# Group-wise loads and stores, later statistics and unsplit x in the last quarter of a group-norm plus 2-D DCT kernel

### What does this kernel compute?

```python
# x: (16, 256, 128, 128) float32
def _gn(v, G=32, eps=1e-5):
    B_, C_, H_, W_ = v.shape
    g = v.reshape(B_, G, C_ // G, H_, W_)
    m = jnp.mean(g, axis=(2, 3, 4), keepdims=True)
    s = jnp.var(g, axis=(2, 3, 4), keepdims=True)
    return ((g - m) / jnp.sqrt(s + eps)).reshape(v.shape)

# dct_filter(n)[v, j] = cos(pi * (0.5 + j) * v / n) / sqrt(n) * (sqrt(2) if v != 0 else 1)
y = jnp.einsum('bchw,vw->bchv', _gn(x), dct_filter(128))
out = x + jnp.einsum('bchv,kh->bckv', y, dct_filter(128))
```

### Which lines change?

Loads and stores go one group at a time (512 KB) instead of two. A load is issued once the group is at most 4 groups ahead of the statistics of the step that is three behind the store just issued, instead of as soon as the ring has room. Batches: the last 16 groups make four batches of 4 instead of two of 8. A batch's chain runs in 4 steps instead of 7 and starts 7 steps ahead of the batch (4 where the batch has no split x) instead of 10; statistics follow it, instead of being 18 steps ahead. Stage 1 of the last 16 groups takes x in fp32 throughout; 13 of them had a split x with GpSimd's subtraction.

```diff
@@
-SINGLE_LOADS = 4
@@ STAGE1
     "FPFPPFPFPFPPFPFP"
-    "FPPPFPPPFPPPPPPP"
+    "FFFFFFFFFFFFFFFF"
 )
@@
-SIZES = (4, 4) + (8,) * 7
+SIZES = (4, 4, 8, 8, 8, 8, 8, 4, 4, 4, 4)
 STARTS = tuple(sum(SIZES[:m]) for m in range(len(SIZES)))
-CHAIN_AHEAD = 10
 FIRST_CHAINS = (-4, 0, 4, 9)
+CHAIN_AHEAD = 7
+CHAIN_AHEAD_UNSPLIT = 4
@@
-LATER_PLACES = ((0, 99), (2, 1), (2, 1), (2, 2), (2, 2), (2, 99), (2, 99), (4, 1), (4, 2), (6, 1))
+LATER_PLACES = ((0, 99), (1, 1), (1, 1), (1, 2), (1, 2), (1, 3), (1, 3), (2, 1), (2, 2), (3, 1))
@@
-TOTAL_PLACES = (2, 4)
+TOTAL_PLACES = (1, 2)
@@
-ROOT_PLACE = 6
+ROOT_PLACE = 3
@@
-RATES_PLACE = 7
+RATES_PLACE = 5
@@
-STATS_LEAD = 18
-FIRST_STATS = {
-    -4: 4, -3: 6, -2: 10, -1: 10, 0: 10, 1: 10, 2: 14, 3: 15, 4: 16, 5: 16, 6: 19, 7: 23, 8: 24, 9: 24,
-    10: 27, 11: 27, 12: 31, 13: 32, 14: 32,
-}
+FIRST_STATS = {-4: 4, -3: 6, -2: 10, -1: 10, 0: 10, 1: 10, 2: 14, 3: 15, 4: 16, 5: 16, 6: 19, 7: 23, 8: 24, 9: 24}
+
+LOAD_MARGIN = 4
@@
+def chain_first(m):
+
+    if m < len(FIRST_CHAINS):
+        return FIRST_CHAINS[m]
+    unsplit = set(STAGE1[STARTS[m]:STARTS[m] + SIZES[m]]) == {FULL}
+    return STARTS[m] - (CHAIN_AHEAD_UNSPLIT if unsplit else CHAIN_AHEAD)
+
+
+def stats_until(step):
 
     if step < FIRST_STEP:
         return 0
-    return min(FIRST_STATS.get(step, step + STATS_LEAD), groups)
+    if step in FIRST_STATS:
+        return FIRST_STATS[step]
+    for m in range(len(FIRST_CHAINS), len(SIZES)):
+        if step <= chain_first(m):
+            ahead = chain_first(m) - step
+            steps = chain_first(m) - chain_first(m - 1)
+            return STARTS[m] + SIZES[m] - SIZES[m] * ahead // steps
+    return sum(SIZES)
@@ def arrival
-            if g < SINGLE_LOADS:
-                return first_loaded[g], 16
-            s = g % RING
-            return loaded[s // PAIR], (g // RING + (1 if s >= SINGLE_LOADS else 0)) * 16
+            return loaded[g % RING], (g // RING + 1) * 16
@@ sync engine
+            def loads_until(g):
+
+                return min(stats_until(g + STAGE2_LAG + 1) + LOAD_MARGIN, g + RING - 1, groups)
@@
-            for g in range(1, SINGLE_LOADS):
-                load_part(g, 0, IMAGES, first_loaded[g])
-            for g in range(SINGLE_LOADS, RING, PAIR):
-                load(g)
-            for g in range(PAIR - 1, groups - PAIR, PAIR):
-                store(g)
-
-                following = g + 1 - 2 * PAIR + RING
-                if RING <= following < groups:
-                    load(following)
-            store_part(groups - 2, 0, IMAGES)
+            load_part(0, IMAGES // 2, IMAGES // 2, loaded[0])
+            for g in range(1, loads_until(0)):
+                load_part(g, 0, IMAGES, loaded[g])
+            for g in range(groups - 1):
+                store_part(g, 0, IMAGES)
+                for following in range(loads_until(g), loads_until(g + 1)):
+                    load_part(following, 0, IMAGES, loaded[following % RING])
             store_part(groups - 1, 0, IMAGES // 2)
             store_part(groups - 1, IMAGES // 2, IMAGES // 2)
```

More of the change, by code:

```diff
@@ L122, in dct_rows @@
     return (f * np.where(v != 0, np.sqrt(np.float32(2.0)), np.float32(1.0))).astype(np.float32)
-def stats_until(step, groups):
+def chain_first(m):
[4 more added lines that the diff above has]
+def stats_until(step):
     if step < FIRST_STEP:
         return 0
-    return min(FIRST_STATS.get(step, step + STATS_LEAD), groups)
+    if step in FIRST_STATS:
[6 more added lines that the diff above has]
+    return sum(SIZES)
 def build(nc, x, dct_t, out):
@@ L135, in build @@
     assert all(STAGE2[g] != FULL or STAGE1[g] == FULL for g in range(groups))
-    assert groups % PAIR == RING % PAIR == SINGLE_LOADS % PAIR == 0
+    assert groups % PAIR == RING % PAIR == 0
     batch_of = [m for m in range(len(SIZES)) for _ in range(SIZES[m])]
-    pairs_in = x.rearrange("b (q c) h w -> (b q) h c w", c=PAIR * IMAGES)
-    pairs_out = out.rearrange("b (q c) h w -> (b q) h c w", c=PAIR * IMAGES)
+    groups_in = x.rearrange("b (q c) h w -> (b q) h c w", c=IMAGES)
+    groups_out = out.rearrange("b (q c) h w -> (b q) h c w", c=IMAGES)
     dc_of_ones = float(dct_rows(P)[0].astype(np.float64).sum() ** 2)
@@ L199, in build @@
         deviation_ps = totals_ps[:, 3 * groups:3 * groups + max(SIZES) * PARTS]
-        first_loaded = [sem(f"first_loaded{i}") for i in range(SINGLE_LOADS)]
         first_half_loaded = sem("first_half_loaded")
-        loaded = [sem(f"loaded{i}") for i in range(RING // PAIR)]
-        stored = [sem(f"stored{i}") for i in range(RING // PAIR)]
+        loaded = [sem(f"loaded{i}") for i in range(RING)]
+        stored = [sem(f"stored{i}") for i in range(RING)]
         dct_loaded = sem("dct_loaded")
@@ L265, in t_bank_read @@
             return t_copied, BANKS * g + bank + 1
-        def chain_first(m):
-            return FIRST_CHAINS[m] if m < len(FIRST_CHAINS) else STARTS[m] - CHAIN_AHEAD
         def chain_place(m, step):
@@ L310, in _, with load_part @@
         def _(sp):
-            def load(g):
-                s = g % RING // PAIR
+            def load_part(g, first, images, signal):
                 if inside(g - RING):
-                    sp.wait_ge(stored[s], g // RING * 16)
+                    sp.wait_ge(stored[g % RING], g // RING * 16)
                 sp.dma_start(
[L317 to L325, removed]
-                ).then_inc(signal, 16)
[L328 to L335, removed]
+                    x_ring[:, g % RING, first * P:(first + images) * P].rearrange("p (i w) -> p i w", w=P),
+                    groups_in[g][:, first:first + images, :],
+                ).then_inc(signal, 16)
             def store_part(g, first, images):
-                s, i = g % RING // PAIR, g % PAIR * IMAGES + first
                 if first + images < IMAGES:
@@ L345, in store_part @@
                 sp.dma_start(
-                    pairs_out[g // PAIR][:, i:i + images, :],
+                    groups_out[g][:, first:first + images, :],
                     x_ring[:, g % RING, first * P:(first + images) * P].rearrange("p (i w) -> p i w", w=P),
-                ).then_inc(stored[s], 16)
+                ).then_inc(stored[g % RING], 16)
+            def loads_until(g):
+                return min(stats_until(g + STAGE2_LAG + 1) + LOAD_MARGIN, g + RING - 1, groups)
             sp.dma_start(dct[:, :], dct_t).then_inc(dct_loaded, 16)
             load_part(0, 0, IMAGES // 2, first_half_loaded)
-            load_part(0, IMAGES // 2, IMAGES // 2, first_loaded[0])
-            for g in range(1, SINGLE_LOADS):
-                load_part(g, 0, IMAGES, first_loaded[g])
-            for g in range(SINGLE_LOADS, RING, PAIR):
-                load(g)
-            for g in range(PAIR - 1, groups - PAIR, PAIR):
-                store(g)
-                following = g + 1 - 2 * PAIR + RING
-                if RING <= following < groups:
-                    load(following)
-            store_part(groups - 2, 0, IMAGES)
+            load_part(0, IMAGES // 2, IMAGES // 2, loaded[0])
[5 more added lines that the diff above has]
+                    load_part(following, 0, IMAGES, loaded[following % RING])
             store_part(groups - 1, 0, IMAGES // 2)
             store_part(groups - 1, IMAGES // 2, IMAGES // 2)
-            for s in range(RING // PAIR):
-                stores = len(range(s, groups // PAIR, RING // PAIR))
-                sp.wait_ge(stored[s], (stores + (2 if s == (groups // PAIR - 1) % (RING // PAIR) else 0)) * 16)
+            for s in range(RING):
+                stores = len(range(s, groups, RING))
+                sp.wait_ge(stored[s], (stores + (1 if s == (groups - 1) % RING else 0)) * 16)
         @block.vector
@@ L498, in step @@
                     chains(g, place := place + 1)
-                for ahead in range(stats_until(g - 1, groups), stats_until(g, groups)):
+                for ahead in range(stats_until(g - 1), stats_until(g)):
                     for bank in range(BANKS if ahead not in BY_SCALAR else 0):
```

### What does the profiler show before the change?

How to read it: one execution, slowest core, us unless ns; L and a number is a source line. 1 busy time by engine, 2 the same in 40 slices (tenths; PEclk the granted TensorE clock), 3 DMA queues, 4 the chain that set the end, 5 groups by cost and what they waited for, 6 DMA issues and landing times.

```text
span 258.9 us, 7040 instructions; the slowest of 8 cores (252.8 to 258.9 us)
## 1 busy us (share of the span) xinstructions
PE 212.0 (82%) x2836; PEld 206.9 (80%) x2836; DVE 199.8 (77%) x335; ACT 183.2 (71%) x277; POOL 157.0 (61%) x169
## 2 busy tenths in 40 slices
PE   6648885999950989996989969869999999798970
PEld 6548884999950989896989869769999999797860
DVE  1548759999733879987988897689999987775890
ACT  3204782676990289985998879958899999899610
POOL 0002651276995066894879777767789777969500
PEclk9858799999996599997999999979999999999995
DMA  5999899999999999999999999999999967454588
GB/s 156 232 254 273 230 257 252 281 284 276 176 296 305 306 300 295 287 300 273 321 292 267 320 304 302 297 311 306 298 309 335 276 182 204 137 172 137 168 238 237
DMA packets 86272, 67.62 MB, mean 261 GB/s; under 512 B 1120, under 2 KB 70880, under 8 KB 86240
## 3 DMA queue, kind: packets, MB, share of 16 engines
q1 hardware_dynamic: 86240, 67.18, 93.2%
HBM read 33.62 MB, written 33.55 MB: 259 GB/s over the span
## 4 chain that ended last, share of the span: by engine, by line
DMA 34%; DVE 16%; ACT 13%; PE 13%; issue 10%; SPq 8%; POOL 2%; DVEq 0%; ACTq 0%; POOLq 0%
DMA x_ring<-x_dram 22%; DMA out_dram<-x_ring 12%; DVE x_ring L475 6%; DVE part_stats L377 6%; SPq L316 6%; ACT th L546 5%; PE t_ps L717 4%; ACT xh L559 3%; ACT x_full L565 3%; DVE tl L452 2%; SPq L323 2%; PE y_ps L696 2%; PE y_ps L698 2%; PE y_ps L697 2%; ACT t_full L548 2%
## 5 line engine op out<-in xcount | busy, mean ns | idle before, releaser
L377 DVE BATCH_NORM_STATS2 part_stats<-x_ring 128x6 f32<-128x512 f32 x124 | 79.0, 680 | 30.5 <-DMA x_ring<-x_dram 30.5
L696 PE MATMUL y_ps<-dh,th 128*128 128x128 f16 x464 | 83.6, 223 | 11.8 <-DVE x_ring L475 10.3
L698 PE MATMUL y_ps<-dh,tl 128*128 128x128 f16 x464 | 83.6, 223 | 0.0
L697 PE MATMUL y_ps<-dl,th 128*128 128x128 f16 x464 | 83.6, 223 | 0.0
L630 POOL TENSOR_TENSOR xl<-x_full,xh 128x1024 f16<-128x1024 f32 x34 | 72.5, 2133 | 18.3 <-ACT x_full L565 18.3
L623 POOL TENSOR_TENSOR tl<-t_full,th 128x1024 f16<-128x1024 f32 x31 | 66.1, 2134 | 23.6 <-ACT t_full L548 23.6
L475 DVE SCALAR_TENSOR_TENSOR x_ring<-y_ps,undo,x_ring 128x1024 f32<-128x1024 f32 (+1 forms) x59 | 73.7, 1254 | 6.9 <-PE y_ps L698 6.4
L717 PE MATMUL t_ps<-dct,x_ring 128*128 128x128 f32 x480 | 67.2, 294 | 13.3 <-DVE tl L452 9.1
L717 PEld LDWEIGHTS t_ps<-dct,x_ring 128*128 128x128 f32 x480 | 61.5, 205 | 15.0 <-issue 11.2
L696 PEld LDWEIGHTS y_ps<-dh,th 128*128 128x128 f16 x464 | 47.5, 102 | 12.2 <-issue 10.6
L546 ACT ACTIVATE th<-t_ps,inverse 128x512 f16<-128x512 f32 x48 | 32.9, 692 | 28.2 <-PE t_ps L717 25.6
(11 more groups left out here) (48 smaller groups left out, 177.4 us busy)
## 6 DMA issues: line engine op xcount, KB each, us to landing
out_dram<-x_ring SPq DMA_DIRECT2D x31, 1024.0 KB, 9.9
x_ring<-x_dram SPq DMA_DIRECT2D x3, 512.0 KB, 8.8
x_ring<-x_dram SPq DMA_DIRECT2D x2, 256.0 KB, 4.0
out_dram<-x_ring SPq DMA_DIRECT2D x1, 512.0 KB, 5.8
out_dram<-x_ring SPq DMA_DIRECT2D x2, 256.0 KB, 5.2
x_ring<-x_dram SPq DMA_DIRECT2D x30, 0.5 KB, 11.2
dct<-dct_dram SPq DMA_DIRECT2D x1, 64.0 KB, 2.1
```

The lines of the kernel that those rows point to most:

```text
L377: nc.vector.bn_stats(into[:, bank, :], x_ring[:, g % RING, bank * BANK:(bank + 1) * BANK]).then_inc(bn_done, 1)
L696: nc.tensor.matmul(into, high, dh[:, :], start=first, stop=False, skip_group_check=True)
L697: nc.tensor.matmul(into, high, dl[:, :], start=False, stop=False, skip_group_check=True)
L698: return nc.tensor.matmul(into, low, dh[:, :], start=False, stop=True, skip_group_check=True)
```

### How long did it take before?

| what | value |
|---|---|
| time, median of 3 runs | 261.14 us (259.47 to 262.09) |
| profiled execution, its own time | 261.31 us |
| its span (slowest core) | 258.9 us (cores: 252.8 to 258.9) |
| PE busy | 212.0 us (82%) |
| VectorE (DVE) busy | 199.8 us (77%) |
| ScalarE (ACT) busy | 183.2 us (71%) |
| GpSimd (POOL) busy | 157.0 us (61%) |
| DMA | 67.62 MB, mean 261 GB/s |

### Faster or slower?

The edit cost 9.0% of the run time.

The changed kernel takes 287.48 us (median of 4 runs, 283.56 to 294.03) against 260.72 us (median of 4 by now): the ratio is 1.090, 95% interval 1.079 to 1.101. The profiled execution took 283.56 us, with a span of 281.8 us where it was 258.9 us. In some executions of any of these kernels one die has a lower clock and the time is longer: ratios that have an interval leave them out, so that they differ a little from the quotient of the medians (two of the changed kernel's four are out), and the first four experiments, whose chip was so in most executions, of the kernel before too, have plain ratios of medians.

The account below looks back on a forecast made before the run. The prediction took the middle as bound by bytes and the end by compute. Its terms, -8 + 13 - 4 = +1 us, less 4 us for an overlap, left -3 us: 258 us, range 250 to 266.

Parts of the forecast that it names:

- -8 us forecast up to group 42: Middle, up to near step 44: at equal bytes steps stand about two further, at 3.3 us a step; 8 us gained.
- +13 in the twelve steps: Steps 44 to 55: late statistics give VectorE 49 us of work, where before they took 36 us; 13 us lost.
- The middle is bound by bytes, the end by compute: DMA engines full until about 200 us, at 315 GB/s; behind it transfers fall to share 0.61, ScalarE and PE busy.
- PE pays about 0.4 us a group for the fp32 products: End: eight fp32 matmuls replace 24 fp16 ones, about 0.4 us a group more; ScalarE loses two 1.17 us passes.
- Less 4 us for the last ten steps: Last ten steps: no ScalarE bound wins back some 8 us, less 4 us for PE; net 4 us gained.
- less 4 us for the overlap: Part of the 13 us overlaps with the earlier kernel's VectorE-bound stretch at 180 to 200 us; 4 us taken off.
- The way to the other side: Steps 44 to 55: VectorE limits, compressed chain adds PE and ScalarE waits, nothing regained; 266 us. Slower by over 1%: 0.30.

Follow-up runs that it names:

- the first four experiments: Transfers alone changed on the kernel before (1.054); changed kernel without its transfers (1.064); with old schedule, keeping transfers and fp32 x (1.048); with statistics earlier (1.069).

### Why was the prediction wrong?

The prediction was 258 us, a little faster than before; measured are 287.48 us against 260.72, a ratio of 1.090.

The main cause has two parts of like size. One is the transfers, above all the form of the loads. With one group (512 KB) to a load, all data moves in 512 B packets, where the loads of two groups had moved in 2 KB packets, and the full DMA engines carry 271 GB/s instead of 294. With nothing but the transfers changed the kernel took 272.63 us against 258.74 (1.054). With the loads in pairs again, and single stores and held-back loads kept, the ratio was 1.013; on the same chip, single loads that were not held back took 270.91 us and pair loads 261.90. The other part is the schedule of the end: late statistics, batches of 4 and a short chain. With everything but the transfers changed (the fp32 x in stage 1 of the last 16 groups too, which cost little by itself), the kernel took 275.36 us (1.064), and from the residual addition of group 42 (of 64) to that of group 54, twelve steps, it needed 52.1 us instead of 37.1. The two together are less than their sum (1.090, not 1.12). The order of the work still gained something in the middle, and that paid for part of the lower rate: the changed kernel reached group 42 only 4.6 us late, and the kernel with the transfers alone 7.8 us late.

Against the measured span the terms stand so: -8 us forecast up to group 42, +4.6 measured; +13 in the twelve steps, +16.9 measured; -4 - 4 for the end and an overlap, 3.1 - 1.8 = +1.3 measured behind them. The first and the last term were off by 12.6 and 9.3 us, the middle one by 3.9.

Point by point:

- Predicted: The middle is bound by bytes, the end by compute. Right. The DMA share was 1.05 from 60 to 200 us, and the loss of rate shows in the time when the rest of the kernel before is kept (1.054).
- Predicted: The change moves the same bytes, so at equal bytes the steps stand further, a gain of 8 us. This is the first step that failed, and the largest. The bytes were the same, the rate was not. The order alone did gain: with the transfers of before, group 42 came at 184.1 us instead of 189.7, which is 5.6 us. Loads were not held back in that run, so the gain came from the later statistics; VectorE waited 9.2 us for loads instead of 30.5. With the group-wise transfers group 42 came at 194.4. The page of before had the clue, in packets of two kinds whose larger kind fits the 30 pair loads. The Trainium skill, page "DMA: Bandwidth & Descriptors", section "Specifications", puts the smallest transfer for the full rate at 512 B. This case's measurement decides otherwise: at full DMA engines, kernels with 512 B packets alone carried 270 to 281 GB/s, and those with pair loads of 2 KB packets 287 to 294 GB/s.
- Predicted: PE pays about 0.4 us a group for the fp32 products, ScalarE is relieved. Right in kind, with little weight. With the group-wise transfers and the old schedule, the fp32 x moved the time from 272.63 to 271.06 us, inside the spread of the runs. PE then sets the pace at 3.2 us a group, where before the twelve steps had gone at 3.1 us each.
- Predicted: Twelve steps take VectorE 49 us instead of 36. The 36 us was right (37.1), and so was the reading that late statistics load VectorE, but 54.0 us were measured. VectorE was busy for 43.0 us of them, less than the 49 us forecast; the rest is waits. PE waited 8.0 us for the two sums of the chains, VectorE 10.7 us for the stage 2 that stood behind them. The step that failed is treating an engine's sum of busy time as the length of the stretch, when the chain makes two engines wait for each other twice in every four steps.
- Predicted: Less 4 us for the last ten steps, less 4 us for the overlap with a stretch that VectorE bound before. Neither came. The part from group 54 to the last addition took 28.3 us instead of 25.2. ScalarE's relief had nothing to give there: before, ScalarE was busy for only 17.9 of the 25.2 us and PE for 22.0, and with the fp32 products PE had 24.8 us of work. The overlap has no source in any run: what the earlier steps gained by fewer statistics is the 5.6 us above, which the first term already held.
- The way to the other side was named: VectorE the limit and the chain adding waits, 266 us. It had the right mechanism for one half, without the changed transfers, which alone give 272.63 us.

That the statistics are late is about half of the schedule's cost: with them kept 15 steps ahead the kernel took 276.48 us (1.069) against 1.090, and the twelve steps 46.9 us. Loads were issued earlier in that run too, but in the twelve steps VectorE waited for no load in either kernel. The other half goes with the chain in 4 steps and the batches of 4; that half was not tried by itself but is what is left, and how it divides between the two is open. Also open is why two groups to a load give 2 KB packets and one group does not, and whether the packets or the size of the transfer set the rate; no run moved 1 MB in 512 B packets. The stores moved in 512 B packets in every kernel, 1 MB or 512 KB large.

The granted clock had a part in the end. In the twelve steps it was 1.00 before, the level of 2.4 GHz throughout, and 0.91 after, with stretches at 1.2 GHz: behind one stand of PE of 2.03 us it was 0.51 from 215.7 to 219 us. It is not the main cause: with all but the transfers changed it was 0.96 and the twelve steps took 52.1 us, with the statistics earlier 0.99 and 46.9 us, against 37.1 us before.

### What carries over to other kernels?

Before a transfer is cut in two, look at the packet line of the profile: if the count per byte would change, the rate of full DMA engines can change with the same bytes (here 271 GB/s instead of 294; single loads instead of pairs cost 9 us on one chip). When a small chain runs through two engines, count its hand-overs and not only its operations. A small matmul that is placed before its operand is ready holds up PE's later work, and then the engine that waits for that work (here 8.0 and 10.7 us in twelve steps); with the chain spread over 7 steps and batches of 8, PE did not wait for it in these steps. Work moved to a later stretch can cost its full length there: of two kernels with the same batches and chain, the one with 5.4 us less work for VectorE was 5.2 us shorter in the twelve steps.

### What was not expected of the hardware?

- Loads of 1 MB from the same tensor moved in 2,048 B packets, loads of 512 KB in 512 B packets (sizes worked out from the counts): 86,272 against 133,328 packets in all, 294 against 271 GB/s at a DMA share of 1.05 and 1.03. Most of the cost lies with the loads: with stores at 512 KB but loads at 1 MB the rate was 287 GB/s.
- The size of the stores and small shifts of the loads counted little. Stores of 512 KB and held-back loads together cost 1.3% when the loads went in pairs. With single loads, 27 groups ahead of the store or 25, the kernel took 270.91 us (1.049) and 272.63 us (1.054); the 22 groups of the changed kernel were not tried alone.
